# Decoded weight groups used from SBUF in place, in another group order, in the last stage of an attention and feed-forward block

## The edit

Only units 0 to 41 (groups 0 to 6) still go through DRAM, in a ring of 12 slots. Units 42 to 65 (groups 7 to 10) are decoded straight into 12 "fresh" slots, laid over buffers of the attention stage that are no longer in use, and TensorE reads them there. The groups are multiplied in the order 0, 1, 7, 2, 8, 3, 4, 9, 5, 6, 10, so that groups from DRAM and groups decoded in place take turns. The decoding itself, its order and the pace of the gating are the same.

```diff
-SPOOLED = 58
+ORDER = [0, 1, 7, 2, 8, 3, 4, 9, 5, 6, 10]
+SPOOLED_GROUPS = 7
+SPOOLED = SPOOLED_GROUPS * PER_GROUP
 LEFTS = 4
 STAGES = 3
-RING = 16
-FIRST_SLOTS = RING // 2 - 2
+SLOTS = 16
+RING = 12
+FRESH = 12
+FIRST_SLOTS = SLOTS // 2 - 2
...
+        fresh = []
+        def unit_at(n):
+            return ring[:, n % RING] if n < SPOOLED else fresh[(n - SPOOLED) % FRESH]
         def target(n):
-            return stage[:, n % STAGES] if n < SPOOLED else ring[:, n % RING]
+            return stage[:, n % STAGES] if n < SPOOLED else unit_at(n)
         def unit_used(eng, n):
             if n >= 0:
                 g, m, _ = unit_place(n)
                 if m < 2:
-                    eng.wait_ge(s_gate_up, 2 * g + 2)
+                    eng.wait_ge(s_gate_up, 2 * ORDER.index(g) + 2)
                 else:
-                    eng.wait_ge(s_down, g + 1)
+                    eng.wait_ge(s_down, ORDER.index(g) + 1)
...
         def high_part(v, n):
             v.wait_ge(s_w, n + 1)
             if n < SPOOLED:
                 need(v, d_spool[n % STAGES], 16 * (n // STAGES))
+            elif n < SPOOLED + FRESH:
+                v.wait_ge(*(s_PV, NY) if n < SPOOLED + 7 else (s_S, NY) if n == SPOOLED + 7 else (s_mm, QT))
             else:
-                unit_used(v, n - RING)
+                unit_used(v, n - FRESH)
...
+        fresh += [v_in[:, :, :, :].rearrange("p a s c -> p (a s c)")[:, j * 2 * UN:(j + 1) * 2 * UN].rearrange(
+            "p (a c) -> p a c", a=2) for j in range(4)]
+        fresh += [pt_pair[:, j, :, :] for j in range(1, PT_RING)]
+        fresh += [heads_low[:, 2, :].rearrange("p (a c) -> p a c", a=2)]
+        fresh += [ring[:, j] for j in range(RING, SLOTS)]
...
         for e in range(2 * NG):
-            last_up = PER_GROUP * (e // 2) + 3
-            ready = 2 * last_up + (5 if last_up < SPOOLED else 4)
+            last_up = PER_GROUP * ORDER[e // 2] + 3
+            ready = 2 * last_up + 4 if last_up >= SPOOLED else 0
             gated_in[e] = max(ready, int(PERIOD_F + 1 + PACE * e))
...
         for n in range(FIRST_SLOTS, SPOOLED):
             g, m, _ = unit_place(n - RING) if n >= RING else (-1, 0, 0)
-            h = PERIOD_F if n < RING else gated_in[2 * g + 1] + (1 if m < 2 else 3)
-            LOAD_IN.setdefault(max(h, 2 * n + 5, PERIOD_F), []).append(n)
+            h = PERIOD_F if n < RING else gated_in[2 * ORDER.index(g) + 1] + (1 if m < 2 else 3)
+            LOAD_IN.setdefault(max(h, PERIOD_F), []).append(n)
...
-            for g in range(1, NG):
-                early = PER_GROUP * g + 4 <= SPOOLED
+            for p in range(1, NG):
+                early = p < NG - 1
                 if not early:
-                    down(g - 1)
-                gate_up(g)
+                    down(p - 1)
+                gate_up(p)
                 if early:
-                    down(g - 1)
+                    down(p - 1)
             down(NG - 1)
```

More of the change, by code:

```diff
@@ L90 @@
 UNITS = NG * PER_GROUP
-SPOOLED = 58
+ORDER = [0, 1, 7, 2, 8, 3, 4, 9, 5, 6, 10]
+SPOOLED_GROUPS = 7
+SPOOLED = SPOOLED_GROUPS * PER_GROUP
+assert sorted(ORDER) == list(range(NG)) and [g for g in ORDER if g < SPOOLED_GROUPS] == list(range(SPOOLED_GROUPS))
 LEFTS = 4
 STAGES = 3
-RING = 16
-FIRST_SLOTS = RING // 2 - 2
+SLOTS = 16
+RING = 12
+FRESH = 12
+FIRST_SLOTS = SLOTS // 2 - 2
 class Count:
@@ L142, in build @@
         hT = hT_all[:, :].rearrange("p (a k s) -> p a k s", a=2, k=KT)
-        ring = hT_all[:, 0:RING * 2 * UN].rearrange("p (r a c) -> p r a c", r=RING, a=2)
-        wo_pair = hT_all[:, RING * UN:RING * UN + 2 * KT * E].rearrange("p (a k n) -> p a k n", a=2, k=KT)
-        assert RING * UN + 2 * KT * E <= 2 * KT * S and RING * 2 * UN <= 2 * KT * S
+        ring = hT_all[:, 0:SLOTS * 2 * UN].rearrange("p (r a c) -> p r a c", r=SLOTS, a=2)
+        wo_pair = hT_all[:, SLOTS * UN:SLOTS * UN + 2 * KT * E].rearrange("p (a k n) -> p a k n", a=2, k=KT)
+        assert SLOTS * UN + 2 * KT * E <= 2 * KT * S and SLOTS * 2 * UN <= 2 * KT * S
         dq = sb("dq", [P, 10 * UN], F32)
@@ L1110, in build @@
         o_rows = sb("o_rows", [P, QT, E], F32, c3)
-        wo_raw = ring[:, FIRST_SLOTS:RING // 2].rearrange("p r a c -> p (r a c)").bitcast(F32).rearrange(
+        wo_raw = ring[:, FIRST_SLOTS:SLOTS // 2].rearrange("p r a c -> p (r a c)").bitcast(F32).rearrange(
             "p (u e) -> p u e", e=E)
@@ L1468, in build @@
         inter = pt_pair[:, 0, :, :].rearrange("p a (e c) -> p e a c", e=INTER)
+        fresh += [v_in[:, :, :, :].rearrange("p a s c -> p (a s c)")[:, j * 2 * UN:(j + 1) * 2 * UN].rearrange(
[3 more added lines that the diff above has]
+        fresh += [ring[:, j] for j in range(RING, SLOTS)]
+        assert len(fresh) == FRESH
         y_norm = o_rows
@@ L1496, in build @@
         FINAL = max(LAST_PERIOD, max(GATED_IN)) + 1
-        for n in range(SPOOLED, UNITS):
-            g, m, _ = unit_place(n - RING)
-            assert gated_in[2 * (g if m == 2 else max(g - 1, 0)) + 1] < 2 * n + 3
+        for n in range(SPOOLED + FRESH, UNITS):
+            g, m, _ = unit_place(n - FRESH)
+            assert gated_in[2 * ORDER.index(g) + 1] + (0 if m < 2 else 2) < 2 * n + 3
         LOAD_IN = {}
@@ L1531, in feed_tensor, with gate_up @@
         def feed_tensor(pe):
-            def gate_up(g, rows=range(QT)):
+            def gate_up(p, rows=range(QT)):
+                g = ORDER[p]
                 q0, w = rows[0] * P, len(rows) * P
                 for t in range(2):
-                    e = 2 * g + t
+                    e = 2 * p + t
                     need(pe, s_it, e - GP + 1)
@@ L1544, in gate_up @@
                                 mm = pe.matmul(gp[:, e % GP, m * QW + q0:m * QW + q0 + w],
-                                               ring[:, n % RING, a, c0:c0 + P], xnT[:, b, k, q0:q0 + w],
+                                               unit_at(n)[:, a, c0:c0 + P], xnT[:, b, k, q0:q0 + w],
                                                start=(k == 0 and a == b), stop=(k == KT - 1 and a == 1))
@@ L1548, in gate_up, with down @@
                         mm.then_inc(s_gate_up, 1)
-            def down(g):
-                pe.wait_ge(s_ilo, 2 * g + 2)
-                last = g == NG - 1
+            def down(p):
+                g = ORDER[p]
+                pe.wait_ge(s_ilo, 2 * p + 2)
+                last = p == NG - 1
                 by_tile = [(t, q) for t in range(2) for q in range(QT)]
@@ L1560, in down @@
                         for a, b in ((0, 0), (0, 1), (1, 0)):
-                            mm = pe.matmul(yp[:, q, c, :], inter[:, (2 * g + t) % INTER, a, q * P:(q + 1) * P],
-                                           ring[:, n % RING, b, c * CH:(c + 1) * CH],
-                                           start=(g == 0 and t == 0 and a == b), stop=(last and t == 1 and a == 1))
+                            mm = pe.matmul(yp[:, q, c, :], inter[:, (2 * p + t) % INTER, a, q * P:(q + 1) * P],
+                                           unit_at(n)[:, b, c * CH:(c + 1) * CH],
+                                           start=(p == 0 and t == 0 and a == b), stop=(last and t == 1 and a == 1))
                     if t == 1 and (last or q == QT - 1):
```

## The program it belongs to

```python
def dequant_nf4(codes, scales):
    vals = NF4[codes].reshape(out_dim, in_dim // 64, 64)
    return (vals * scales[:, :, None]).reshape(out_dim, in_dim)

Wg, Wu, Wd = (dequant_nf4(codes, scales) for each of gate, up, down)   # 2752 x 1024, 2752 x 1024, 1024 x 2752
x = x + layernorm(attention(layernorm(x)))
h = layernorm(x)
x = x + layernorm((silu(h @ Wg.T) * (h @ Wu.T)) @ Wd.T)
```

## The kernel as it stood

| what | before |
|---|---|
| time, median of 3 runs | 1022.16 us (1015.49 to 1024.72) |
| time of the profiled execution | 1015.58 us |
| its span, slowest core (core 6) | 1013.8 us |
| spans of the other cores | 998.2 to 1008.6 us |
| HBM read, written | 163.73 MB, 49.95 MB |
| unit stores to DRAM, loads from DRAM | 58 and 58, 512 KB each |
| TensorE busy | 781.3 us (77%) |

### Profiler output for the unedited kernel

How to read it: one execution, slowest core, us unless ns; L and a number is a source line. 1 busy time by engine, 2 the same in 40 slices (tenths; PEclk the granted TensorE clock), 3 DMA queues, 4 the chain that set the end, 5 groups by cost and what they waited for, 6 DMA issues and landing times.

```text
span 1013.8 us, 13791 instructions; the slowest of 8 cores (998.2 to 1013.8 us)
## 1 busy us (share of the span) xinstructions
PE 781.3 (77%) x5129; PEld 446.0 (44%) x5129; DVE 637.6 (63%) x866; ACT 680.6 (67%) x789; POOL 466.4 (46%) x337
## 2 busy tenths in 40 slices
PE   1699988939988876868745688778786986858865
PEld 1344433414533432434313455555546754536633
DVE  6657445634477774788755498998476344454574
ACT  3489677846588786676964487887656575575771
POOL 2234244333367674665773476776722222223231
PEclk9999999869998988898957797999799999879988
DMA  9767889847767678766779689897335999999631
GB/s 278 192 182 189 241 245 242 225 140 141 219 160 182 176 164 213 199 164 147 160 157 270 168 188 207 220 220 185 95 83 157 293 267 273 287 294 275 157 83 41
DMA packets 88277, 197.30 MB, mean 195 GB/s; under 512 B 10513, under 2 KB 40977, under 8 KB 88082
## 3 DMA queue, kind: packets, MB, share of 16 engines
q1 hardware_dynamic: 76978, 172.83, 60.0%
q0 software_dynamic: 9504, 17.31, 12.5%
q10 hardware_dynamic: 1728, 6.29, 2.0%
HBM read 163.73 MB, written 49.95 MB: 211 GB/s over the span
## 4 chain that ended last, share of the span: by engine, by line
issue 21%; DVE 20%; PE 17%; DMA 15%; POOL 12%; SPq 7%; ACT 6%; DVEq 0%; POOLq 0%; ACTq 0%
DMA dq<-scaled_scales 9%; PE high_banks L738 5%; POOL stage L273 4%; ACT dq L261 3%; DVE maxima L901 2%; POOL rot L1008 2%; DVE rot L1092 2%; DMA v_rows<-v_out 2%; DVE dq L289 2%; DVE maxima L905 2%; DVE dq L283 2%; POOL r_pair L1000 2%; DMA heads_q<-q_pairs 2%; DMA dq<-in_wv 2%; PE low_banks L1561 1%
## 5 line engine op out<-in xcount | busy, mean ns | idle before, releaser
L261 ACT ACTIVATE dq<-dq 128x1024 f32<-128x1024 f32 (+1 forms) x396 | 392.7, 1046 | 94.8 <-DVE dq L279 46.9
L273 POOL TENSOR_TENSOR stage<-dq,stage 128x1024 f16<-128x1024 f32 x58 | 124.2, 2142 | 204.1 <-DVE stage L269 204.1
L738 PE MATMUL high_banks<-wv_pair,hT_all 128*128 128x512 f16 x720 | 166.0, 391 | 10.5 <-DVE v_out L639 10.5
L289 DVE SCALAR_TENSOR_TENSOR dq<-dq 128x1024 f32<-128x1024 f32 x66 | 89.7, 1359 | 101.2 <-DMA dq<-scaled_scales 100.6
L1168 POOL TENSOR_TENSOR pt_pair<-probs,pt_pair 128x1024 f16<-128x1024 f32 x48 | 114.9, 2402 | 70.5 <-ACT probs L1254 53.1
L1544 PE MATMUL high_banks<-heads_low,hT_all 128*128 128x256 f16 (+1 forms) x1152 | 123.0, 269 | 24.7 <-DMA hT_all<-weight_units 16.8
L1023 PE MATMUL low_banks<-hT_all,wt_pair 128*128 128x512 f16 (+1 forms) x552 | 111.2, 364 | 21.9 <-DVE wt_pair L451 17.5
L1544 PEld LDWEIGHTS high_banks<-heads_low,hT_all 128*128 128x128 f16 x1152 | 106.2, 100 | 42.1 <-DMA hT_all<-weight_units 19.0
L738 PEld LDWEIGHTS high_banks<-wv_pair,hT_all 128*128 128x128 f16 x720 | 71.5, 101 | 98.9 <-issue 22.7
L283 DVE SCALAR_TENSOR_TENSOR dq<-dq 128x1024 f32<-128x1024 f32 x66 | 111.4, 1687 | 1.8 <-ACT dq L261 1.6
L1008 POOL TENSOR_TENSOR rot<-rot 128x512 f32<-128x512 f32 (+1 forms) x40 | 61.7, 1542 | 95.5 <-DVE rot L1092 95.5
(11 more groups left out here) (142 smaller groups left out, 1231.7 us busy)
## 6 DMA issues: line engine op xcount, KB each, us to landing
dq<-scaled_scales SPq DMA_DIRECT2D x132, 256.0 KB, 6.9
weight_units<-stage SPq DMA_DIRECT2D x58, 512.0 KB, 8.8
hT_all<-weight_units SPq DMA_DIRECT2D x58, 512.0 KB, 19.4
v_rows<-v_out SPq DMA_DIRECT2D x16, 520.0 KB, 6.8
v_in<-v_rows SPq DMA_DIRECT2D x8, 1040.0 KB, 10.6
heads_low<-in_x SPq DMA_DIRECT2D x16, 512.0 KB, 9.2
k_pairs<-r_pair SPq DMA_DIRECT2D x32, 256.0 KB, 3.7
heads_k<-k_pairs SPq DMA_DIRECT2D x64, 128.0 KB, 6.3
```

Of the source, the lines that this page charges most:

```text
L261: a.activation(to, from_, ACT.Prelu, bias=bias, scale=scale, alpha=slope).then_inc(s_bend, 1)
L273: pool.tensor_tensor(target(n)[:, 1, :], left[:, n % LEFTS, :], target(n)[:, 0, :], ALU.subtract).then_inc(s_wlo, 1)
L289: v.scalar_tensor_tensor(out=left[:, n % LEFTS, :], in0=left[:, n % LEFTS, :], scalar=SHIFT, in1=scale_in[:, n % 2, :], op0=ALU.add, op1=A ...
L738: mm = pe.matmul(vp[:, i % 2, n, :], hT[:, a, k, i * P:(i + 1) * P], wv_pair[:, b, k, n * CH:(n + 1) * CH], start=(k == 0 and a == b), sto ...
```

## Measured

Run time went down by 2.7%.

| what | before | after |
|---|---|---|
| time, median | 1023.12 us (1015.49 to 1024.72) | 989.98 us (988.28 to 992.53) |
| ratio | | 0.9727, 95% interval 0.9682 to 0.9772 |
| span of the profiled execution (core 6) | 1013.8 us | 987.8 us |
| last stage on core 6: TensorE's first gate product to the end of its last down product | 763.7 to 1004.6 us, 240.9 | 768.0 to 978.0 us, 210.0 |
| the same stage, median of the 8 cores | 238.4 us | 207.5 us |

The change took 33 us off the time by the medians of four executions each (3.2%), and 2.7% by the ratio, which is some 28 us; in 19 other executions of the kernel before the median was 1018.5 us. Some executions on this chip show one die at a lower clock and take some per cent longer: the medians of the experiments include them, and the ratios leave them out.

What follows compares the result with a forecast made beforehand. The prediction took full DMA engines to bound the last stage, with TensorE the limit afterwards. Saving 36 us of TensorE's waits, less perhaps 8 us for a lower clock, gave 28 us: 994 us, between 981 and 1012.

Steps and rivals of the forecast that it cites:

- Traffic: Last stage: 16 stores and 16 of 52 loads go, about 17 of 52 MB; DMA no longer sets the pace.
- Waits of TensorE: Last stage: of 56 us, 7.9 for normalized rows stay and 12 for first loads, gating, late units; saves 36 us.
- What held decoding up: Last stage before the change: ScalarE, which decodes and gates with VectorE, is held up by 26.6 us of waiting for codes.
- way to the other side: Code and scale latencies keep decoding at 9 us per unit; TensorE stalls on groups 8 to 10; about 1026 us.
- Clock: TensorE in the last stage: clock 1.00 while starved, 0.89 when that eased; costs perhaps 8 us.
- Sum: Whole kernel: 36 us of waits saved, less 8 us for the clock, gives 28 us; predicted 994 us.
- The limit after the change: Last stage: decoding 22 units takes 160 to 180 us, so TensorE's own work, about 185 us, becomes the limit.

## Review

### Why the prediction was right, and which step of it failed

The main cause of the gain is DMA traffic: the last stage moved 36.1 MB in place of 52.9 MB on the slowest core, so the scale broadcasts, which share the SyncE queue with the unit stores and loads, landed in a median of 7.0 us in place of 14.1. VectorE's wait for them fell from 42.6 to 5.0 us, decoding from 9.7 to 8.5 us per unit, and TensorE's waits from 56.0 to 20.0 us. Two runs show that it is the bytes and, but for a few us, not the route: the old kernel with the same stores, loads, waits and order, but 64 KB in place of 512 KB for the 32 transfers concerned, took 0.9726 of the old time, where the change took 0.9727, and its last stage 211.5 us on the median core, where the old kernel took 238.4 and the change 207.5; and the new kernel with 32 stores of 512 KB put back, which no work waits for, took 1.0063 of the old time.

Point by point:

- **Traffic.** Said: 52 MB before, 36 MB after, DMA no longer full. Right: 52.9 and 36.1 MB, share 0.69 to 0.92 between 770 and 890 us.
- **Waits of TensorE.** Said: of 56 us about 20 stay (7.9 for the normalized rows, 12 for the rest), 36 us saved. Right: 20.0 stay, 7.7 and 12.3.
- **What held decoding up.** Said: ScalarE, by 26.6 us of waiting for codes. That counted two of the three kinds of codes, which together made it wait 34.6 us, and it left out the wait that then went: VectorE waited 42.6 us for scales before and 5.0 after, while the wait for codes fell only to 25.6. Taking the bytes out was right; the path by which they acted, scales in the queue of the stores and loads, was not in the sum; scales stood only in its way to the other side.
- **Clock: right in size by luck.** Said: TensorE ran at clock 1.00 while it was starved and at 0.89 when that eased, so a busier TensorE loses some 8 us. TensorE's time without its waits did grow from 184.9 to 190.0 us, 5.1 us. But the rows before do not show an easing: TensorE was busy for 24.86 of 30 us at clock 1.00 (800 to 830 us) and for 23.84 at 0.89 (860 to 890 us). With the bytes cut on the old route, it was busy for all of 30 us at 1.00 and for 22.37 at 0.89 in the next 30, and its time without its waits was 179.2 us, not longer. The 5.1 us go with a clock that was lower in the whole program in the executions of the change, 0.860 against 0.895 in the profiled ones, ahead of the last stage too. The granted clock between 770 and 830 us was 0.81 (of 2.4 GHz) where it had been 1.00. The Trainium skill, page "TensorE: Matmul & The Clock Gate", Part 1, states a peak-current limit that takes a die's TensorE clock to 13/16; the 0.81 here is that ratio, but no run here shows what brought it about.
- **Sum.** Said: 28 us, 994 us. The span of the profiled executions fell by 26.0 us and the median by 33 us, to 989.98; by the ratio it was some 28 us. In the terms of the sum the stage saved 36.0 us of waits and lost 5.1 us of TensorE's time. The 4.3 us by which the stage began later was not in the sum; of it 3.4 us come from the projection ahead, unchanged work whose 96 matmuls took 24.31 us on core 6 in place of 20.88, at a granted clock of 0.86 in place of 1.00.
- **The limit after the change: this step failed.** Said: decoding needs 7.2 us per unit, 160 to 180 us for 22 units, and TensorE with 185 us becomes the limit. Measured: a third of the gate and up products left out, 35 to 45 us of TensorE, took 3.6 us off the stage (203.9 against 207.5 us on the median core), and the time stayed (0.9734 of the old, where the change took 0.9727). Decoding alone ran at 8.0 us per unit there: 176 us for 22 units, inside the range given, but the stage also holds 6 us ahead of unit 42, 10 us for the last unit and 9 us for the products behind it, and that makes 201 us on that core. The prediction compared 160 to 180 us with TensorE's 185 and left these 25 us out. That adding up TensorE's work and waits gave the right size for a stage that TensorE does not set is luck too.
- **What sets it instead.** In the 187 us that decoding took for 22 units after the change, ScalarE was busy for 143.9 us, 6.5 us per unit; of the 43 us that it idled, 25.6 went to waiting for codes and 11.0 to VectorE's part of the gating. With 3 us of activations per unit left out the stage took 193.8 to 201.8 us on cores 4 to 7, in place of 201.2 to 210.0, and the time 0.9625 of the old; with TensorE's cut on top the stage took 197.6 us on the median core and the time 0.967, not less; ScalarE was then idle for codes for 66 us. So ScalarE's activations set some 10 us of the stage, and the next limit below is not TensorE's work. By the trace it is the loop from a unit's low part to the issue of later codes to their arrival; that is argued and not shown, as codes issued earlier, or a third code buffer, were not tried.
- **The way to the other side,** decoding held by the latency of codes and scales, was given as what would keep 9 us per unit and leave TensorE waiting as long as before. It is half true: the codes' latency stayed (8.7 to 9.7 us before, 7.9 to 9.4 after) and their waits are the largest that ScalarE has left, but the scales' latency went with the bytes and fell by half, and decoding ran at 8.5 us per unit.

That scales gained and codes hardly did goes with how they are issued: scales behind the 512 KB transfers in the SyncE queue, codes in GpSimd's own. No run issued the scales from another queue, so the share of the queue in it is not shown. The Trainium skill, page "DMA: Bandwidth & Descriptors", section "Queues, rings and completion order", states that each DMA engine takes turns between the queue rows that have work, packet by packet. The trace fits that: with the unit loads of the SyncE queue landing in a median of 19.7 us or of 7.7, the codes' medians moved by less than 2 us.

### What to carry to other kernels

Where a stage has its DMA engines full, count the bytes that can be taken out of it, and look for the small transfers that stand in the same queue behind large ones: their latency, not the large transfers', may be what holds the work up. When TensorE's idle time goes away, that doesn't yet make TensorE the limit: add to every other path what lies ahead of and behind it in the stage before comparing the lengths. Removing bytes on the old route and adding them on the new one are two cheap edits that tell traffic from ordering.

### What was not expected of the hardware

With the change, the granted clock was lower in the whole program, also in the stages that had not changed: 0.860 to 0.865 as the mean of the cores in all four executions, against 0.895 in the profiled one before. The same 720 matmuls of the first stage took a mean of 412 ns in place of 391:

```profile
L738 PE MATMUL high_banks<-wv_pair,hT_all 128*128 128x512 f16 x720 | 166.0, 391 | 10.5 <-DVE v_out L639 10.5
```

```profile
L751 PE MATMUL high_banks<-wv_pair,hT_all 128*128 128x512 f16 x720 | 177.4, 412 | 3.3 <-DVE v_out L652 3.3
```

The idle time in front of them fell from 10.5 to 3.3 us and took up part of it. The new kernel with the stores put back showed 391 ns and a clock of 0.89, and the new kernel with fewer matmuls in the last stage 391 ns and 0.89 too, so the new program as such doesn't bring the low clock about; its cause is open. How many us it cost the change is not known either: no execution of the unaltered new kernel at the higher clock is on record.
